# Adjacency words turned into bytes by the transfer, issued by Pool, into 36 byte buffers

## The chip, the cores and the metric

The kernel runs on one core of a Trainium2 chip. The metric is the device time of one execution in microseconds.

## The reference

Two graph layers over N = 8192 nodes with D = 128 features each. `adj` is an 8192 x 8192 int32 matrix of zeros and ones (one in about a thousand is set).

```python
h = relu(layernorm(x))
e = leaky_relu(h @ a[:d] + (h @ a[d:]).T, 0.01)
x = x + softmax(where(adj > 0, e, -9e15), axis=1) @ h
h = relu(layernorm(x))
x = x + (adj == 1) @ (h @ w1) + (adj == 2) @ (h @ w2) + (adj == 3) @ (h @ w3) + bias
```

The fast path of the kernel covers an adjacency of zeros and ones, so only `w1` counts; it checks the adjacency on the way, and a general path, not taken here, stands behind it.

## The kernel before, in words

The host lays the transposed adjacency out as `adjG`: for each of eight blocks of 1024 destination columns (`NB`, `WB`) and each group of four source tiles of 128 nodes, 128 rows of 4 x 1024 int32. The unit of work is half of such a group, two source tiles against one block: 128 partitions x 2048 words, 1 MB, each row 8 KB in one piece. There are 32 units in a block and 256 in all (`NU`). A unit is called n, its block i, its place in the block `pos`, its pair of source tiles p; `unit_order` gives p for each place.

**Prologue.** The x tiles are loaded, normalised and projected on the two halves of `a` in eight steps. Pool sums each step's h into `total` (L1025). VectorE bounds the scores, ScalarE takes exponentials (L964 to L966) and weighs the values (`weigh_values`, L942), Pool casts them to fp16 (L1028) and VectorE makes the low half (`value_tails`, L1211).

**First stage, the attention.** For each unit n, in this order:

- SP loads 1 MB of int32 into one of `RAW` = 6 raw buffers (L105). It has issued six before the loop; the load of n + 6 follows the conversion of n.
- ScalarE converts the words into bytes (`convert`, L893): fp8 2.0, whose byte is 64, for an edge, in one of `KEPT` = 12 byte buffers `a8`. The rest of ScalarE's work (`partial`, `root`, `norm`, `copy`, `heads`) stands between the conversions at fixed places of a block. `partial(i-1)` is at place 7 of block i and waits for TensorE's last direct unit of block i-1.
- SP stores the 256 KB of bytes to the scratch tensor `a8d` (L856), unless the unit is direct.
- VectorE makes two masks of 128 x 1024 from the bytes, the destination's `rise` and the source's `ranks` (L1094), into one of `MASKS` = 3 buffers `both`.
- TensorE does 48 matmuls with 128x129 outputs (`weigh`, L1359, L1361, L1363).

Behind a block, at places 2 and 4 of the next, VectorE does `finish` (it waits until TensorE has done the whole block, divides and adds x) and `measure`; ScalarE and TensorE turn and project the new rows (L1391, L1399) at places 14 and 16, and these are the values `vw` of the second layer for that block's nodes.

**Direct units.** In block i the values of blocks 0 to i-1 are there already, so for p < 4i the second layer's product is done at once from the bytes (`add_near`, L1381, eight matmuls 128x512 ahead of the unit's 48); VectorE checks these bytes (L1103). There are 4i such units in block i: 112 of 256. In block 1 they stand at places 19, 23, 27 and 31, in block 2 at 3, 7, 11 and so on, in later blocks spread evenly. The first direct unit of a block waits until ScalarE's `partial` has emptied the two banks.

**Second stage.** The other 144 units' bytes come back from `a8d` in loads of 512 KB a block (`LOADS`), through four places `again` (L875): three in the raw buffers, one in `both`. VectorE checks them (L1114), TensorE multiplies (L1409), and the sums are turned, added to x and stored.

All engines run programs written out in their order; waits are semaphores. A load waits for nothing but its own engine's place in the program and the semaphores named at it.

## Time and profile before

| what | value |
|---|---|
| median of the runs | 1306.3 us |
| the profiled execution's own time | 1306.03 us |
| its span | 1304.4 us |
| TensorE busy | 1234.8 us (95%) |
| VectorE busy | 921.1 us (71%) |
| ScalarE busy | 593.3 us (45%), of it conversions 479.2 us |
| Pool busy | 63.1 us (5%) |
| DMA | 378.24 MB, mean 290 GB/s |
| loads of the adjacency | 256 of 1024 KB, issued by SP |
| stores of bytes | 144 of 256 KB, issued by SP |

The span is the time from the first to the last instruction of the profiled execution. Busy time of an engine counts an instant once, though TensorE's matmuls overlap (a matmul's own 0.22 us is longer than the 0.058 us from one to the next). The page cuts the span into 40 slices of 32.6 us; a digit is the busy share in tenths. A row of the timeline reads: start, duration, engine, line, operation, tiles, and in brackets the idle time ahead of it with what ended it.

### The profile page before, as it was taken

The page shows a single profiled execution, that of the slowest core. Times are in us where ns is not written, and L with a number is a line of the kernel's source. Part 1 is how long each engine was busy: PE and PEld are TensorE (multiplying, and loading weights), DVE is VectorE, ACT ScalarE, POOL GpSimd, SP SyncE. Part 2 cuts the span into 40 slices and gives each one's busy share as a digit, 9 for nine tenths or more (in the row PEclk, how much of TensorE's full clock was granted, in tenths as well). Part 3 has the DMA queues.
Part 4 walks back from the last instruction along what each step waited for, and adds up shares of the span by engine and source line. Part 5 has one row for each costly group of instructions (what it writes and reads, how often), then busy time and mean ns, then how long its engine had stood idle before and what let it go on. Part 6 is the DMA issues. An engine that isn't in the chain of part 4 may idle for free.

```text
span 1304.4 us, 33507 instructions
## 1 busy us (share of the span) xinstructions
PE 1234.8 (95%) x14800; PEld 986.0 (76%) x14800; DVE 921.1 (71%) x1291; ACT 593.3 (45%) x536; POOL 63.1 (5%) x65
## 2 busy tenths in 40 slices
PE   4878979996999999999999999999999999999997
PEld 3878979995998898888888888888788654444443
DVE  6378898886879878977887788678766545564323
ACT  5777756655675576467357623762453010000000
POOL 3321100000000000000000000000000000000000
PEclk9999999998999999999999999999999999999999
DMA  9049999999999899789867966694664291973312
GB/s 324 17 170 420 420 418 414 419 418 421 350 405 418 346 364 420 300 294 422 357 259 282 420 259 257 255 419 181 233 231 182 69 367 57 332 281 137 140 54 67
DMA packets 91365, 378.24 MB, mean 290 GB/s; under 512 B 8576, under 2 KB 25024, under 8 KB 58448
## 3 DMA queue, kind: packets, MB, share of 16 engines
q1 hardware_dynamic: 76368, 348.19, 67.7%
q0 software_dynamic: 6400, 23.66, 5.2%
q10 hardware_dynamic: 8448, 4.20, 1.1%
q8 instruction: 118, 1.93, 0.6%
q14 instruction: 31, 0.25, 0.1%
HBM read 326.17 MB, written 49.84 MB: 288 GB/s over the span
## 4 chain that ended last, share of the span: by engine, by line
PE 76%; DMA 14%; DVE 4%; ACT 4%; issue 1%; SPq 0%; ACTq 0%; DVEq 0%
PE fp_bank L1409 18%; PE fp_bank L1381 14%; DMA fp_adj<-in_adjG 14%; PE fp_bank L1361 14%; PE fp_bank L1359 13%; PE fp_bank L1363 13%; ACT fp_a L893 2%; PE fp_bank L1457 1%; DVE fp_seen L1114 1%; PE fp_bank L1399 1%; DVE fp_both L1094 1%; ACT fp_values L952 1%; DVE fp_stats L1218 1%; PE fp_bank L1448 1%; PE fp_bank L1435 1%
## 5 line engine op out<-in xcount | busy, mean ns | idle before, releaser
L1094 DVE SCALAR_TENSOR_TENSOR fp_both<-fp_rise,fp_ranks,fp_a 128x1024 f32<-128x1024 f32 x512 | 633.5, 1282 | 182.4 <-issue 128.0
L1359 PE MATMUL fp_bank<-fp_ef,fp_both 128*128 128x129 f16 x4096 | 719.7, 220 | 19.8 <-DVE fp_ef L1211 13.6
L1361 PE MATMUL fp_bank<-fp_ef,fp_both 128*128 128x129 f16 x4096 | 720.0, 224 | 0.0
L1363 PE MATMUL fp_bank<-fp_ef,fp_both 128*128 128x129 f16 x4096 | 719.4, 219 | 0.0
L893 ACT ACTIVATE fp_a<-fp_adj 128x2048 fp8e4<-128x2048 int32 x256 | 479.2, 1906 | 142.4 <-DMA fp_adj<-in_adjG 133.4
L1359 PEld LDWEIGHTS fp_bank<-fp_ef,fp_both 128*128 128x128 f16 x4096 | 398.8, 97 | 35.4 <-issue 22.3
L1361 PEld LDWEIGHTS fp_bank<-fp_ef,fp_both 128*128 128x128 f16 x4096 | 401.3, 98 | 13.4 <-issue 0.3
L1363 PEld LDWEIGHTS fp_bank<-fp_ef,fp_both 128*128 128x128 f16 x4096 | 410.0, 100 | 0.0
L1381 PE MATMUL fp_bank<-fp_a,fp_values 128*128 128x512 fp8e4 x896 | 213.3, 381 | 11.2 <-ACT fp_part L906 11.2
L1409 PE MATMUL fp_bank<-fp_adj,fp_values 128*128 128x512 fp8e4 x832 | 184.8, 381 | 0.0
L1409 PEld LDWEIGHTS fp_bank<-fp_adj,fp_values 128*128 128x128 f16 x832 | 81.7, 98 | 95.3 <-issue 1.7
L1381 PEld LDWEIGHTS fp_bank<-fp_a,fp_values 128*128 128x128 f16 x896 | 83.3, 98 | 91.7 <-issue 13.1
L1114 DVE SCALAR_TENSOR_TENSOR fp_seen<-fp_adj,fp_seen 128x1024 int32<-128x1024 int32 x52 | 63.7, 1224 | 51.3 <-DMA fp_adj<-a_scratch 49.5
L1103 DVE SCALAR_TENSOR_TENSOR fp_seen<-fp_a,fp_seen 128x512 int32<-128x512 int32 x112 | 76.6, 684 | 0.0
L1409 PE MATMUL fp_bank<-fp_both,fp_values 128*128 128x512 fp8e4 x320 | 72.3, 379 | 0.0
L1409 PEld LDWEIGHTS fp_bank<-fp_both,fp_values 128*128 128x128 f16 x320 | 31.3, 98 | 38.0 <-issue 0.5
L919 ACT ACTIVATE fp_tmp<-fp_xin,fp_shift,fp_rstd 128x128 f32<-128x128 f32 x64 | 25.5, 480 | 64.4 <-DVE fp_shift L1158 64.4
L906 ACT ACTIVATE fp_part<-fp_bank,fp_bcol,fp_unscale 128x512 f32<-128x512 f32 x14 | 10.1, 771 | 64.4 <-PE fp_bank L1381 64.4
L911 ACT ACTIVATE fp_std<-fp_var 128x8 f32<-128x8 f32 x8 | 1.6, 204 | 80.2 <-DVE fp_var L1152 80.2
L1114 DVE SCALAR_TENSOR_TENSOR fp_seen<-fp_both,fp_seen 128x1024 int32<-128x1024 int32 x20 | 24.5, 1225 | 19.0 <-DMA fp_both<-a_scratch 18.2
L1457 PEld LDWEIGHTS fp_bank<-fp_aw,fp_hT 128*128 128x128 f32 x128 | 29.0, 332 | 9.6 <-ACT fp_hT L959 9.6
L1457 PE MATMUL fp_bank<-fp_aw,fp_hT 128*128 128x2 f32 x128 | 27.8, 340 | 8.4 <-ACT fp_hT L959 8.4
(116 smaller groups left out, 397.8 us busy)
## 6 DMA issues: line engine op xcount, KB each, us to landing
fp_adj<-in_adjG SPq DMA_DIRECT2D x256, 1024.0 KB, 14.5
a_scratch<-fp_a SPq DMA_DIRECT2D x144, 256.0 KB, 15.8
fp_adj<-a_scratch SPq DMA_DIRECT2D x52, 512.0 KB, 6.2
fp_both<-a_scratch SPq DMA_DIRECT2D x20, 512.0 KB, 6.5
fp_values<-in_x SPq DMA_DIRECT2D x8, 512.0 KB, 7.2
fp_xin<-in_x POOLq DMA_DIRECT2D x8, 512.0 KB, 6.0
x_scratch<-fp_xin POOLq DMA_DIRECT2D x8, 512.0 KB, 6.7
fp_ef<-x_scratch POOLq DMA_DIRECT2D x2, 2048.0 KB, 17.7
```

Of the source, the lines that this page charges most:

```text
L893: nc.scalar.activation(a8[:, n % KEPT, :], raw[:, n % RAW, :], ACT.Copy, scale=MARK, saturate=True).then_inc(kept, 1)
L919: nc.scalar.activation(tmp[:, t, :], xin[:, t, :], ACT.Relu, bias=shift[:, t:t + 1], scale=rstd[:, t:t + 1]).then_inc(normed, 1)
L952: nc.scalar.activation(h[:, t, 0:D], h[:, t, 0:D], ACT.Relu, bias=shift0[:, t:t + 1], scale=rstd0[:, t:t + 1]).then_inc(normed0, 1)
L1094: nc.vector.scalar_tensor_tensor(out=both[:, n % MASKS, jj, :, :].rearrange("p w k -> p (w k)").bitcast(F32), in0=rise[:, i % 2, :], scala ...
L1103: nc.vector.scalar_tensor_tensor(out=seen[:, 0:UNIT // 4], in0=a8[:, n % KEPT, :].bitcast(I32), scalar=OTHER_BITS, in1=seen[:, 0:UNIT // 4 ...
L1114: nc.vector.scalar_tensor_tensor(out=seen[:, :], in0=again[f % SLOTS][:, i % H, :, :].rearrange("p j w -> p (j w)") .bitcast(I32), scalar= ...
L1359: nc.tensor.matmul(acc(i, t), hi, ef[:, j, 0, :], start=fresh, stop=False, skip_group_check=True)
L1361: nc.tensor.matmul(acc(i, t), hi, ef[:, j, 1, :], start=False, stop=False, skip_group_check=True)
L1363: last = nc.tensor.matmul(acc(i, t), lo, ef[:, j, 0, :], start=False, stop=False, skip_group_check=True)
L1381: last = nc.tensor.matmul(near(half), vw[:, j, k, :], a8[:, n % KEPT, at:at + 512], start=(first and jj == 0 and k == 0), stop=False, skip ...
L1409: last = nc.tensor.matmul(chunk(c), vw[:, g * GT + jj, k2, :], again[f % SLOTS][:, k, jj, half * 512:(half + 1) * 512], start=(fresh and j ...
L1457: last = nc.tensor.matmul(bank[:, 2 + c % 2, 2 * t:2 * t + 2], hT[:, c % 2, t * P:(t + 1) * P], aw[:, :], start=True, stop=True)
```

## The change

The transfer itself turns each int32 word into a byte. Such a transfer has to be issued by Pool. The raw buffers and the conversions on ScalarE are gone; their space goes to 36 byte buffers (before: six raw of 8 KB a row and twelve of 2 KB; now 36 of 2 KB, the same 72 KB). An edge's byte is now 1, which as fp8 is 2 to the power -9; the constants follow. Up to `FLIGHT` = 12 loads are in flight, each with a semaphore of its own. The second stage's four places `again` and the partial sums move into the byte buffers.

```diff
-MARK = 2.0
-MARK_BYTE = 64.0
-RAW = 6
-KEPT = 12
+MARK = 2.0 ** -9
+MARK_BYTE = 1.0
+KEPT = 36
+FLIGHT = 12
+AGAIN_AT = 4
+PART_AT = 28
+CHORE_A = 42
+CHORE_B = 54
...
 # SP
-                for n in range(RAW):
-                    edges.load(sp, n)
                 for n in range(NU):
...
-                    sp.wait_ge(kept, n + 1)
-                    if n + RAW < NU:
-                        edges.load(sp, n + RAW)
                     if not direct(n):
+                        sp.wait_ge(adj_in[n % FLIGHT], in_by(n))
+                        if STORED_TO[n] > 1:
+                            sp.wait_ge(a8_out[n % FLIGHT], 16 * (STORED_TO[n] - 1))
...
 # ScalarE
-                def convert(n):
-                    act.wait_ge(adj_in[n % RAW], 16 * (n // RAW + 1))
...
-                    nc.scalar.activation(a8[:, n % KEPT, :], raw[:, n % RAW, :], ACT.Copy, scale=MARK,
-                                         saturate=True).then_inc(kept, 1)
...
-                convert(0)
-                convert(1)
                 act.wait_ge(bounded, 2)
...
-                    if n >= 2:
-                        convert(n)
...
 # Pool
+                def load(n):
+                    i, pos, p = UNITS[n]
+                    old = n - KEPT
+                    if n >= FLIGHT:
+                        pool.wait_ge(adj_in[n % FLIGHT], in_by(n - FLIGHT))
+                    if old >= 0:
+                        pool.wait_ge(masks_ready, 2 * (old + 1))
+                        if direct(old):
+                            pool.wait_ge(direct_done, DIRECT_TO[old])
+                            pool.wait_ge(checked, DIRECT_TO[old])
+                        pool.wait_ge(a8_out[old % FLIGHT], 16 * STORED_TO[old])
+                    pool.sem_inc(pool_step, 1)
+                    pool.dma_start(a8[:, n % KEPT, :].bitcast(U8),
+                                   adjG[i * NG + p // 2, :, p % 2 * 2:p % 2 * 2 + 2, :].rearrange("p t w -> p (t w)")
+                                   ).then_inc(adj_in[n % FLIGHT], 16)
...
+                    for n in range(4 * c, 4 * c + 4):
+                        load(n)
                 for g in range(NLC):
                     pool.wait_ge(weighted, (g + 1) * LC)
...
+                for n in range(32, NU):
+                    i, pos = (n - CHORE_A) // UB - 1, (n - CHORE_A) % UB
+                    if i >= 0 and pos == 0:
+                        keep(i)
+                    i, pos = (n - CHORE_B) // UB - 1, (n - CHORE_B) % UB
+                    if i >= 0 and pos == 0:
+                        fetch(i + 1)
+                    load(n)
...
 # VectorE's masks, and TensorE's add_near alike
-                    dve.wait_ge(kept, n + 1)
+                    dve.wait_ge(adj_in[n % FLIGHT], in_by(n))
```

`keep(i)` holds the three transfers a block that Pool issued before as well (`rise` for block i + 2, the store of the new rows, the store of the partial sums); they now stand between the loads.

On Pool, in the prologue, behind the first load of x for `finish`, before:

```order
14 L1006 DMA fp_xin<-in_x 128x8x128
15 L1022 COPY fp_part<-fp_values 128x1024
16 L1025 TENSOR_TENSOR fp_part<-fp_part,fp_values 128x1024 x7
17 L1028 CAST fp_ef<-fp_values 128x8x129
18 L1033 TENSOR_TENSOR fp_part<-fp_part 128x512
```

and now, with the semaphores that a load waits for (`fp_adj_in0` is that of loads 0, 12, 24 and so on):

```order
34 L997 DMA fp_a<-in_adjG 128x2048 [waits fp_adj_in10]
35 L997 DMA fp_a<-in_adjG 128x2048 [waits fp_adj_in11]
36 L1032 TENSOR_TENSOR fp_part<-fp_part,fp_values 128x1024 [waits fp_totalled,fp_norm_seen]
37 L997 DMA fp_a<-in_adjG 128x2048 [waits fp_adj_in0]
38 L997 DMA fp_a<-in_adjG 128x2048 [waits fp_adj_in1]
39 L997 DMA fp_a<-in_adjG 128x2048 [waits fp_adj_in2]
40 L997 DMA fp_a<-in_adjG 128x2048 [waits fp_adj_in3]
41 L1032 TENSOR_TENSOR fp_part<-fp_part,fp_values 128x1024 [waits fp_totalled,fp_norm_seen]
42 L997 DMA fp_a<-in_adjG 128x2048 [waits fp_adj_in4]
43 L997 DMA fp_a<-in_adjG 128x2048 [waits fp_adj_in5]
44 L997 DMA fp_a<-in_adjG 128x2048 [waits fp_adj_in6]
45 L997 DMA fp_a<-in_adjG 128x2048 [waits fp_adj_in7]
46 L1037 CAST fp_ef<-fp_values 128x8x129 [waits fp_weighted]
```

Four loads stand behind each of the eight sums, and all 32 ahead of the first cast of the values.

On ScalarE, where the prologue ends, before:

```order
32 L960 ACT_TABLE_LOAD
33 L960 ACTIVATE fp_warm<-fp_std 128x1
34 L893 ACT_TABLE_LOAD [waits fp_adj_in0]
35 L893 ACTIVATE fp_a<-fp_adj 128x2048
36 L893 ACTIVATE fp_a<-fp_adj 128x2048 [waits fp_adj_in1]
37 L964 ACT_TABLE_LOAD
38 L964 ACTIVATE fp_src<-fp_off 128x64 [waits fp_bounded]
39 L965 ACTIVATE fp_grown<-fp_off 128x64
```

and now:

```order
32 L941 ACT_TABLE_LOAD
33 L941 ACTIVATE fp_warm<-fp_std 128x1
34 L943 ACTIVATE fp_src<-fp_off 128x64 [waits fp_bounded]
35 L944 ACTIVATE fp_grown<-fp_off 128x64
36 L945 ACTIVATE fp_grown<-fp_srise 128x64
```

Two conversions and two table loads have gone from ahead of the exponentials; the 254 other conversions have gone from the loop over the units in the same way, so that `partial`, `root` and the others follow each other directly.

## Rows read from the trace of the kernel before

**Rows 1.** The page: span, busy time, and tenths in 40 slices.
```profile
span 1304.4 us, 33507 instructions
...
PE 1234.8 (95%) x14800; PEld 986.0 (76%) x14800; DVE 921.1 (71%) x1291; ACT 593.3 (45%) x536; POOL 63.1 (5%) x65
...
PE   4878979996999999999999999999999999999997
...
DMA  9049999999999899789867966694664291973312
```

**Rows 2.** Busy time by stretch, PE to POOL; clock, DMA share, GB/s.
```profile
20.00:32.00 12.00, 9.81 (x48) 9.41 (x48) 7.84 (x49) 8.24 (x22) 3.98 (x3) 1.00 1.01 419
40.00:60.00 20.00, 17.82 (x87) 17.42 (x86) 4.46 (x36) 14.29 (x34) 6.51 (x3) 1.00 0.00 0
...
100.00:140.00 40.00, 36.18 (x592) 35.57 (x589) 35.54 (x36) 31.36 (x37) 4.36 (x3) 0.96 1.02 419
...
340.00:400.00 60.00, 60.00 (x917) 55.49 (x915) 49.14 (x44) 41.44 (x25) 0.56 (x1) 1.00 1.00 394
```

**Rows 3.** Chain of waits from 340 us (start, us, what): block 2.
```profile
342.15 0.88 PE fp_bank L1391 x8
...
350.29 1.84 PE fp_bank L1399 x16
...
373.20 1.73 PE fp_bank L1381 x8
...
385.99 1.73 PE fp_bank L1381 x8
```

**Rows 4.** Chain of waits of the whole span: second stage's first matmuls.
```profile
1032.77 20.72 PE fp_bank L1409 x96
```

**Rows 5.** Waits from 76 to 311 us: us, times, longest.
```profile
ACT fp_a L893 <- DMA fp_adj<-in_adjG: 76.3, 53, 6.2
...
DVE fp_both L1094 <- ACT fp_a L893: 26.3, 27, 3.2
...
PE fp_bank L1359 <- DVE fp_ef L1211: 13.6, 7, 5.3
```

**Rows 6.** TensorE's instructions at four places (start, us, idle before).
```profile
76.58 0.27 PE L1359 MATMUL fp_bank<-fp_ef,fp_both 128*128 128x129 f16 x1 [5.32 <-DVE fp_ef L1211]
...
190.96 0.27 PE L1359 MATMUL fp_bank<-fp_ef,fp_both 128*128 128x129 f16 x1 [4.29 <-DVE fp_both L1094]
...
304.32 0.59 PE L1381 MATMUL fp_bank<-fp_a,fp_values 128*128 128x512 fp8e4 x1 [11.24 <-ACT fp_part L906]
...
319.20 0.38 PE L1381 MATMUL fp_bank<-fp_a,fp_values 128*128 128x512 fp8e4 x1
```

**Rows 7.** VectorE at the boundary of blocks 0 and 1.
```profile
183.43 0.16 DVE L1122 COPY fp_den<-fp_bank 128x6 f32<-128x6 f32 x1
...
188.34 4.86 DVE L1094 SCALAR_TENSOR_TENSOR fp_both<-fp_rise,fp_ranks,fp_a 128x1024 f32<-128x1024 f32 x4
...
195.49 9.65 DVE L1094 SCALAR_TENSOR_TENSOR fp_both<-fp_rise,fp_ranks,fp_a 128x1024 f32<-128x1024 f32 x8
```

**Rows 8.** All engines before the first masks.
```profile
62.20 3.71 ACT L893 ACTIVATE fp_a<-fp_adj 128x2048 fp8e4<-128x2048 int32 x2
...
65.14 0.20 DVE L1257 TENSOR_SCALAR fp_srise<-fp_z 128x64 f32<-128x64 f32 x1
...
67.22 0.26 ACT L964 ACTIVATE fp_src<-fp_off 128x64 f32<-128x64 f32 x1
```

**Rows 9.** DMA from 10, 200 and 1121 us: KB each, us to landing.
```profile
DMA packets 4180, 3.07 MB, mean 307 GB/s; under 512 B 114, under 2 KB 3980, under 8 KB 4115
...
fp_adj<-in_adjG SPq DMA_DIRECT2D x31, 1024.0 KB, 16.8
...
fp_a<-part_scratch POOLq DMA_DIRECT2D x1, 1536.0 KB, 23.1
```

**Rows 10.** Pool's instructions from 395 us.
```profile
398.26 0.56 POOL L1046 DMA_DIRECT2D fp_rise<-rise_scratch  x1 [66.62 <-DVE fp_both L1094]
```

More of the change, by code:

```diff
@@ L89 @@
 DIRECT_TO = list(itertools.accumulate(int(direct(n)) for n in range(NU)))
-STORED_TO = [sum(1 for m in range(n % KEPT, n + 1, KEPT) if not direct(m)) for n in range(NU)]
-class Adjacency:
-    def __init__(self, ph, adjG):
-        self.adjG = adjG
-        self.raw = ph.sb("adj", [P, RAW, UNIT], I32)
-        self.adj_in = [ph.sem(f"adj_in{b}") for b in range(RAW)]
-    def load(self, sp, n):
-        i, pos, p = UNITS[n]
-        sp.dma_start(self.raw[:, n % RAW, :],
-                     self.adjG[i * NG + p // 2, :, p % 2 * 2:p % 2 * 2 + 2, :].rearrange("p t w -> p (t w)")
-                     ).then_inc(self.adj_in[n % RAW], 16)
+STORED_TO = [sum(1 for m in range(n % FLIGHT, n + 1, FLIGHT) if not direct(m)) for n in range(NU)]
 class Phase:
@@ L744, in fast_layers @@
         ranks = ph.sb("ranks", [P, 2, NT])
-        edges = Adjacency(ph, adjG)
-        raw, adj_in = edges.raw, edges.adj_in
         a8 = ph.sb("a8", [P, KEPT, UNIT], F8)
@@ L780, in named @@
             return [ph.sem(n) for n in names]
-        a8_out = slots("a8_out", KEPT)
-        kept, masks_ready, masks_used, direct_done, checked = named(
-            "kept", "masks_ready", "masks_used", "direct_done", "checked")
+        a8_out = slots("a8_out", FLIGHT)
+        adj_in = [ph.pool_dma_sem(f"adj_in{b}") for b in range(FLIGHT)]
+        masks_ready, masks_used, direct_done, checked = named(
+            "masks_ready", "masks_used", "direct_done", "checked")
         weighed, fin, part_out, unseen = named("weighed", "fin", "part_out", "unseen")
@@ L1068, in _ @@
                         pool.wait_ge(checked, NDIRECT)
-                        for b in range(KEPT):
-                            pool.wait_ge(a8_out[b], 16 * max(STORED_TO[n] for n in range(b, NU, KEPT)))
+                        for b in range(FLIGHT):
+                            pool.wait_ge(a8_out[b], 16 * max(STORED_TO[b::FLIGHT]))
                     first = 0 if s else 1
```

65 lines of the change are left out of this document (34 added, 31 removed).

## The prediction

> **What bounds the kernel now.** I read the page first, then the stretches, then who waited for whom, and last single instructions at the places where TensorE stands still.
>
> TensorE is busy 1234.8 of 1304.4 us [rows 1]. A program that already keeps its main engine at 95% gives back little, so the question is where the other 5% lies. The slices of the page put it in the first quarter: there the DMA digit stands at 9 in slices 4 to 15 while PE shows 6 to 9; after that PE shows 9 to the end [rows 1]. The table by stretch says the same in numbers: from 100 to 140 us the DMA share is 1.02 at 419 GB/s and PE has 36.2 of 40 us; from 340 to 400 us PE has all of its time, though the DMA engines are still full [rows 2].
>
> How much is lost there can be counted. A unit (two source tiles against 1024 columns) is 48 matmuls on TensorE. In block 2 the eight-matmul group of a direct unit comes every 12.79 us (373.20, 385.99) and takes 1.73 us; between two of them lie four units, so one unit costs (12.79 - 1.73) / 4 = 2.765 us [rows 3]. TensorE begins unit 0 at 76.58 and the direct group of unit 71 at 319.20 [rows 6]: 242.6 us. The work in between is 71 x 2.765 = 196.3, five direct groups (units 51, 55, 59, 63, 67) 8.65, and one turn and projection 0.88 + 1.84 = 2.7 [rows 3]: 207.7 us. So 34.9 us are lost before 320 us. About 1.5 of them are unit 0 at half clock (its first matmul lasts 0.27 us and the ones behind it 0.32, against 0.22 at full clock), which any start pays. So 33.4 us is what a perfect supply could win before 320 us. Behind it hardly anything: from 340 us on PE is never idle in its row [rows 2]. And the second stage, from 1032.8 us, already runs at TensorE's rate: its first 96 matmuls take 0.216 us each [rows 4], and PE shows 9 to the end.
>
> Who holds TensorE up: ScalarE's conversion waits for the adjacency DMA (76.3 us in 53 waits), VectorE's masks for the conversion (26.3), TensorE for VectorE (13.6) [rows 5], and once 11.24 us for ScalarE's `partial` [rows 6]. The last is an order effect: `partial(1)` stands on ScalarE behind conversions which wait for DMA. The other large one, 4.29 us at 190.96 [rows 6], is the block boundary: VectorE does `finish(0)` from 183.43 to 188.34 [rows 7] with only three masks ahead.
>
> **The change, part by part.**
>
> *The traffic.* Before, a unit is a 1 MB load (1.049 MB) and, if not direct (144 of 256), a 256 KB store (0.262 MB): 3.1 us at 420 GB/s. TensorE wants one each 2.765 us in block 0. The new load reads the same 1.049 MB and writes a quarter. No row shows a DMA that casts. From below: if only the bytes written counted, it would take 0.262 / 0.42 = 0.62 us. If the bytes read count, at 419 GB/s (20 to 32 us, nearly adjacency loads alone [rows 2]), 2.5 us. From above: loads with short rows, the x tiles, run at about 290 GB/s (307 in the mean with some longer rows among them [rows 9]), which gives 3.6 us; the slowest Pool transfer in the trace, 1.5 MB in 23.1 us beside others [rows 9], would give 15. I take c = 2.5 us, the row it is nearest to: the same 8 KB rows of the same tensor. The ends stay for the range.
>
> *The depth.* Before, six raw buffers are full soon after 32 us and the DMA engines stand still: from 40 to 80 us they move nothing [rows 2]. Now 32 loads are issued while the layer norm runs, four behind each of Pool's eight sums. From about 17 us (x tiles landed) at 2.5 us each, unit 31 lands near 17 + 80 + 2 = 99 us, where TensorE is at unit 7. The stores (0.62 us) then come on top, and 1.25 us for each 512 KB transfer of x, `rise` and partial sums. At the end of block 1 (64 loads, 60 stores, 6 others) DMA stands at 17 + 160 + 37 + 7.5 = 222 us. TensorE: start 74.8, 1.5 of slow clock, then 88.5 for a block's 32 units, plus 4i direct groups and 2.7 of turn and projection in block i, plus the boundary stalls below: 165, 266, 373, 485, 604 and 730 us at the ends of blocks 0 to 5. The supply is 44 us ahead and the 36 buffers become the limit, not the rate. Everything in the 33.4 us that came from DMA goes.
>
> *ScalarE.* 256 conversions of 1.9 us (two in 3.71 [rows 8]) go. They are on the path at two places. Two of them stand from 62.20 to 65.91 before the exponentials, and a table load behind them; VectorE had the bounds ready at 65.14 + 0.20, so `src` starts at 65.4 in place of 67.22: 1.8 us [rows 8]. And the 11.24 us wait [rows 6] goes, since `partial(1)` can run as soon as TensorE has done unit 63.
>
> *Pool.* Issuing costs 0.56 us for a transfer of one piece a row [rows 10] and 0.90 for eight; 256 loads are 143 to 230 us of an engine that is 5% busy. Hidden, but with a new wait. Pool passes loads 12 to 31 only as the load twelve before has landed, and TensorE's first unit needs Pool's cast of the first values behind load 31, and VectorE's tail behind that. Load 19 lands at 17 + 20c + 2; with issue 0.6, Pool's cast 1.1 and VectorE's tail 1.2, TensorE can start at 22 + 20c = 72 us. The other chain gives 76.58 - 1.8 = 74.8. So it is hidden as long as c < 2.64: thin cover, and each 0.1 us beyond costs 2 us at the start (which a later lateness of DMA swallows).
>
> In the stretch where VectorE is busy 49 of 60 us [rows 2], Pool's DMA instruction at 398.26 lasts 0.56 us [rows 10], no longer than elsewhere. The Trainium skill (SBUF — State Buffer, "Who interferes with whom") says that a DMA issued by GpSimd can be starved of descriptors while VectorE holds the port pair the two share in its two-port modes. By that page's example (about 620 ns alone, 3100 beside a copy) an issue would take 3.1 us, longer than a unit, and the sum would lose some 10 us; by the row it loses nothing, and I go by the row.
>
> *VectorE.* A unit's masks take 2.40 us back to back (four units in 9.65 [rows 7]), so block 0 costs it 77 + 8 tails x 1.2 + 1 = 88 us, TensorE 88.5. It stays ahead by under 2 us, so Pool's casts, which now all fall beside the first masks, may cost 0 to 3 us; I take 0.5. The boundaries remain. Block 1: mask 34 cannot start before unit 31 is done, then `finish` 4.9 us and mask 35: 2.4 + 4.9 + 2.5 = 9.8 against three units 8.3, so 1.9 us with hand-over, and 1.6 more at unit 37, where `measure` (193.2 to 195.49) sits [rows 7]. Block 2, whose direct unit 67 covers the first of the two: 1.8. In all 5.8 us stay of the 33.4.
>
> *The rest.* SP's 144 stores now hang on landings and not on conversions; nobody on the path waits for them. The second stage's loads find their places free earlier than now, and its first waits are not TensorE's: 0. Checks and scales change constants only: 0.
>
> **Sum.** 33.4 - 5.8 + 1.8 = 29.4 us, from the profiled execution's own 1306.0 us: 1276.6. The median shown is 1306.3, so I say 1277.
>
> **The rivals.**
>
> *A, slower: the casting load runs below 325 GB/s.* Everything above rests on c. DMA reaches the end of block 4 at 17 + 160c + 74 (120 stores) + 22 (18 others) = 113 + 160c; TensorE wants to be there at 604, so up to c = 3.06 nothing is lost and from there each 0.1 costs 16 us. The gain of 29 us is gone at 3.24. At 3.6 (the x rows' 290 GB/s) the worst point is the end of block 5, 17 + 192 x 3.6 + 82 + 27 = 817 against 730: 87 us late, 1364 us. For it: packing four words into one is work that no row prices. Against: nothing in the rows but that read rate.
>
> *B, much slower: a load takes twice as long or more.* Either the casting path halves the rate or Pool's transfers carry a fixed time that twelve in flight don't hide. With c = 5 the first stage is DMA from end to end: 17 + 256 x 5 + 89 (144 stores) + 37 = 1423, then 7 us for the last unit and 271.6 of second stage, about 1700 us. For it: the 15 us a MB of Pool's slowest transfer [rows 9]. Against it: 31 loads in 100 us, each landing 16.8 us after its issue [rows 9], show that depth hides latency here. The Trainium skill (DMA: Bandwidth & Descriptors, "Anatomy of one DMA") fits a GpSimd-issued DMA as 2.0 us plus bytes over 436 GB/s, 4.4 us for 1 MB. If none of the 2.0 overlapped, that rule would give about 1550 us; no row here has two Pool loads of this size in flight.
>
> *C, the feed was not the cause.* If the stalls are VectorE's (three masks, `finish`, Pool beside it), the gain is the `partial` wait and the start: 11.2 + 1.8, 1293 us. The same figure comes from c = 3.15. Against: the stalls of block 0 follow a conversion which waits for DMA.
>
> **Chances.** Forecast (1270 to 1286) 0.53; C and what lies up to 1303 0.11; within 0.2% 0.02; A 0.15; B and worse 0.19.
>
> That is faster 0.64, same 0.02 (within 2.6 us, what can be told from no change here), slower 0.34. The range goes from 1266 (no boundary stall left, and the start at 72) to 1400, which takes in A; B stays out. The likeliest case's own range is 1270 to 1286.
>
> **What would show it.** Right: adjacency loads land every 2.5 us from 17 us on; TensorE starts near 75 us; no wait for `adj_in` behind it; the direct group of unit 67 follows unit 66 at once; ScalarE under 130 us busy; first stage ends near 1003. Wrong: DMA at 9 in all slices up to 900 us at under 330 GB/s; Pool's waits for `adj_in`, and TensorE starting later than 80 us (each us beyond 75 tells c = 2.64 + 0.05).

## The result and the profile after

| | before | after |
|---|---|---|
| median, us | 1306.11 (1304.31 to 1306.60, 4 runs) | 1293.21 (1292.90 to 1295.86, 4 runs) |
| ratio | | 0.9908, 95% interval 0.9891 to 0.9925 |
| span of the profiled execution | 1304.4 | 1291.5 |
| TensorE busy | 1234.8 | 1229.9 |
| ScalarE busy | 593.3 | 115.7 |
| Pool busy | 63.1 | 200.2 |
| first unit, first stage's end | 76.58, 1032.55 | 77.30, 1019.33 |

The change wins 12.9 us. The prediction said 29.4. The page of the kernel after, the same lines as [rows 1] and the issues of DMAs (KB each, median us to landing):

```profile
span 1291.5 us, 33495 instructions
...
PE 1229.9 (95%) x14800; PEld 982.5 (76%) x14800; DVE 927.7 (72%) x1291; ACT 115.7 (9%) x278; POOL 200.2 (16%) x321
...
PE   4869989979999999999999999999999999999997
...
DMA  9999999999999999999998888761100291963412
...
fp_a<-in_adjG POOLq DMA_DIRECT2D x256, 256.0 KB, 29.9
...
fp_xin<-in_x POOLq DMA_DIRECT2D x8, 512.0 KB, 12.1
x_scratch<-fp_xin POOLq DMA_DIRECT2D x8, 512.0 KB, 18.5
```

The hole in the DMA digits (the 0 and 4 of [rows 1]) is filled, and DMA is full to slice 21. TensorE's 6 of [rows 1], its tenth digit, is gone, but the ninth (258 to 291 us) is now a 7: one stall is left there. The last two rows are its trace: the x load took 6.0 us in the median before and the x store 6.7. From 200 to 300 us the DMA engines of the kernel before were full too (417 GB/s), and there one x load and one x store took:

```profile
fp_xin<-in_x POOLq DMA_DIRECT2D x1, 512.0 KB, 9.9
...
x_scratch<-fp_xin POOLq DMA_DIRECT2D x1, 512.0 KB, 8.8
```

The stretches of [rows 2] now:

```profile
20.00:32.00 12.00, 9.81 (x48) 9.41 (x47) 7.85 (x49) 8.24 (x22) 8.25 (x10) 1.00 1.06 107
40.00:60.00 20.00, 17.80 (x87) 17.41 (x87) 4.60 (x38) 14.21 (x34) 9.85 (x13) 1.00 1.06 107
100.00:140.00 40.00, 37.91 (x653) 37.65 (x654) 39.86 (x39) 0.00 (x0) 11.65 (x22) 1.00 1.06 189
340.00:400.00 60.00, 60.00 (x933) 55.17 (x930) 49.98 (x62) 1.44 (x2) 10.43 (x19) 1.00 1.06 181
```

For a transfer that casts, the last column counts the bytes written. 0.262 MB at 107 GB/s is 2.45 us a unit, with the DMA engines full (share 1.06), and 1.049 MB of words read in that time are 428 GB/s. A reader who takes 107 GB/s for the load on memory is wrong by a factor of four.

Who waited between 76 and 311 us, to be held against [rows 5] (TensorE also waited for VectorE's tails, 8.9 us in 3 waits):

```profile
POOL fp_a L997 <- DVE fp_both L1100: 78.6, 31, 4.4
POOL fp_a L997 <- DMA a_scratch<-fp_a: 62.4, 24, 2.8
...
PE fp_bank L1365 <- DVE fp_both L1100: 14.2, 5, 9.3
...
DVE fp_xin L1142 <- DMA fp_xin<-in_x: 9.1, 1, 9.1
```

No mask waits for adjacency any more: the waits of 76.3 and 26.3 us are gone. Pool's waits are those of a supply that has run ahead to the end of its 36 buffers: load n needs the buffer of unit n - 36. What frees that buffer last is the store of its bytes, also where the profile names VectorE's masks, as the first row does. For load 73, issued at 206.80, the masks of unit 37 were done at 188.8 and load 61 had landed at 202.7, but the store of unit 37 landed at 206.1; of loads 36 to 85 each one is issued within 1.5 us of that store's landing, but for the first four, which stand behind Pool's casts. In place of the waits that went stands one wait of VectorE for x. VectorE at that place, unit 67 (start, us, engine, line, operation, idle before):

```profile
276.56 0.20 DVE L1139 RECIPROCAL fp_inv<-fp_den 128x8 f32<-128x8 f32 x1
285.89 2.19 DVE L1142 SCALAR_TENSOR_TENSOR fp_xin<-fp_mean_h,fp_alone,fp_xin 128x128 f32<-128x128 f32 x8 [9.12 <-DMA fp_xin<-in_x]
...
290.06 2.47 DVE L1100 SCALAR_TENSOR_TENSOR fp_both<-fp_rise,fp_ranks,fp_a 128x1024 f32<-128x1024 f32 x2
```

TensorE there:

```profile
292.68 0.27 PE L1365 MATMUL fp_bank<-fp_ef,fp_both 128*128 128x129 f16 x1 [9.29 <-DVE fp_both L1100]
```

And Pool, which issued the x store of block 0 at 207.91 and the x load of block 1 at 245.42:

```profile
207.91 0.93 POOL L1009 DMA_DIRECT2D x_scratch<-fp_xin  x1
...
242.67 0.53 POOL L997 DMA_DIRECT2D fp_a<-in_adjG  x1 [1.46 <-DMA x_scratch<-fp_xin]
245.42 0.90 POOL L983 DMA_DIRECT2D fp_xin<-in_x  x1 [2.23 <-DMA a_scratch<-fp_a]
```

The store landed at 244.84 (36.9 us) and the load at 285.86 (40.4 us); `finish(1)` could begin at 276.77.

**Where TensorE's time goes.** For every kernel I took, unit by unit, the time from the start of a unit's last matmul to that of the next unit's, less the shortest time that the same unit had in any of the kernels. (A stall that all have is therefore in no column: 1.9 us at unit 35, 0.5 at unit 4.) The row of e8_half_words is of its one run. Us:

| kernel | first unit starts | units 1 to 31 | 35 to 38 | 39 to 66 | 67 to 70 | 71 to 255 | stage ends | median |
|---|---|---|---|---|---|---|---|---|
| before | 76.58 | 11.2 | 4.9 | 1.6 | 13.3 | 1.1 | 1032.55 | 1306.1 |
| after | 77.30 | 3.6 | 1.6 | 0 | 11.5 | 1.1 | 1019.33 | 1293.2 |
| e2_chores_early | 76.97 | 3.6 | 1.6 | 0 | 2.2 | 1.1 | 1010.36 | 1283.4 |
| e3_flight6 | 77.00 | 6.3 | 1.6 | 0 | 7.7 | 4.2 | 1020.79 | 1291.5 |
| e4_loads24 | 74.67 | 3.5 | 1.6 | 0 | 27.2 | 1.1 | 1032.61 | 1304.9 |
| e7_depth12 | 74.88 | 3.7 | 3.0 | 1.2 | 2.7 | 1.1 | 1010.82 | 1283.2 |
| g1_depth6 | 74.03 | 11.9 | 5.4 | 1.1 | 2.2 | 1.1 | 1020.71 | 1294.4 |
| e8_half_words | 74.47 | 3.9 | 1.6 | 0 | 2.2 | 1.1 | 1007.34 | 1281.1 |
| f1_early_heads | 77.21 | 0 | 1.6 | 0.1 | 2.2 | 1.1 | 1006.83 | 1280.7 |
| f2_combined | 73.96 | 0 | 1.6 | 0 | 2.2 | 1.1 | 1003.05 | 1276.8 |
| e1_x_on_act | 77.08 | 6.2 | 1.6 | 0 | 2.2 | 46.0 | 1056.91 | 1331.9 |
| g2_x_on_act | 77.37 | 6.0 | 1.6 | 0 | 2.2 | 1.1 | 1012.50 | 1286.0 |

(g1_depth6 has 1.2 more in units 32 to 34.) The second stage is 272.2 us after and was 271.9 before. So the change's gain is 7.6 (units 1 to 31) + 3.3 + 1.6 + 1.8 (units 67 to 70), less 0.7 at the start: 13.6 against 13.2 us in the stage's end, the rest being rounding and how long unit 0 is at half clock.

### The profile page after: what moved, and what is told of

It reads as the page before. It is cut to its first block, busy times and chain, and to the rows that moved or that the text cites. A ratio compares the mean times of both kernels' runs of the same rounds, so it can differ in the third digit from the quotient of the medians.

```text
span 1291.5 us, 33495 instructions
## 1 busy us (share of the span) xinstructions
PE 1229.9 (95%) x14800; PEld 982.5 (76%) x14800; DVE 927.7 (72%) x1291; ACT 115.7 (9%) x278; POOL 200.2 (16%) x321
## 4 chain that ended last, share of the span: by engine, by line
PE 74%; DMA 12%; SPq 7%; issue 3%; DVE 3%; POOL 1%; ACT 0%; POOLq 0%; DVEq 0%
PE fp_bank L1415 18%; PE fp_bank L1387 14%; PE fp_bank L1367 14%; PE fp_bank L1365 13%; PE fp_bank L1369 13%; SPq L844 7%; DMA fp_a<-in_adjG 4%; DMA fp_xin<-in_x 3%; DMA x_scratch<-fp_xin 3%; DMA a_scratch<-fp_a 2%; DVE fp_seen L1120 1%; PE fp_bank L1405 1%; DVE fp_both L1100 1%; PE fp_bank L1441 1%; POOL fp_a L997 0%
## 5 line engine op out<-in xcount | busy, mean ns | idle before, releaser
L997 POOL DMA_DIRECT2D fp_a<-in_adjG x256 | 135.9, 534 | 630.9 <-PE fp_bank L1387 263.5
L1387 PE MATMUL fp_bank<-fp_a,fp_values 128*128 128x512 fp8e4 x896 | 211.6, 379 | 0.0
L1415 PE MATMUL fp_bank<-fp_a,fp_values 128*128 128x512 fp8e4 x832 | 184.5, 381 | 0.0
L1415 PEld LDWEIGHTS fp_bank<-fp_a,fp_values 128*128 128x128 f16 x832 | 81.5, 98 | 95.1 <-issue 1.2
L1387 PEld LDWEIGHTS fp_bank<-fp_a,fp_values 128*128 128x128 f16 x896 | 83.0, 98 | 79.4
L1120 DVE SCALAR_TENSOR_TENSOR fp_seen<-fp_a,fp_seen 128x1024 int32<-128x1024 int32 x52 | 63.7, 1224 | 51.4 <-DMA fp_a<-a_scratch 49.6
L1336 DVE SCALAR_TENSOR_TENSOR fp_ef<-fp_bank,fp_unscale,fp_a 128x512 f32<-128x512 f32 x14 | 10.4, 750 | 32.4 <-PE fp_bank L1415 32.4
## 6 DMA issues: line engine op xcount, KB each, us to landing
a_scratch<-fp_a SPq DMA_DIRECT2D x144, 256.0 KB, 27.2
```

The costliest lines, as they stand in the source:

```text
L997: pool.dma_start(a8[:, n % KEPT, :].bitcast(U8), adjG[i * NG + p // 2, :, p % 2 * 2:p % 2 * 2 + 2, :].rearrange("p t w -> p (t w)")).then_ ...
L1120: nc.vector.scalar_tensor_tensor(out=seen[:, :], in0=again[f % SLOTS][:, i % H, :, :].rearrange("p j w -> p (j w)") .bitcast(I32), scalar= ...
L1387: last = nc.tensor.matmul(near(half), vw[:, j, k, :], a8[:, n % KEPT, at:at + 512], start=(first and jj == 0 and k == 0), stop=False, skip ...
L1415: last = nc.tensor.matmul(chunk(c), vw[:, g * GT + jj, k2, :], again[f % SLOTS][:, k, jj, half * 512:(half + 1) * 512], start=(fresh and j ...
```

## The experiments

All intervals are against the kernel before, run on the same chip beside them.

**e2_chores_early: Pool's x store, `rise` and partial-sum transfers nine loads earlier in its program, the x load ten.**

```diff
-CHORE_A = 42
-CHORE_B = 54
+CHORE_A = 33
+CHORE_B = 44
```

> Edit to the changed kernel: two numbers only. The store of a block's new rows moves nine loads up in Pool's program (CHORE_A 42 to 33) and the load of the next x ten up (CHORE_B 54 to 44); both stay in Pool's queue, behind as many loads as before. Theory Q: each of the two still takes 37 to 40 us, but the store is issued at about 181 us in place of 208 and the load at about 219 in place of 245, so x lands near 258, before finish(1) asks at 276.8; the wait of 9.1 us goes: 1282 to 1283 us. Theory R (DMA engines late as a whole): moving the place changes nothing that matters, 1291 to 1293. A third possibility: Pool now waits for finish itself and issues loads late; then waits for adj_in show up on TensorE or VectorE from block 5 on, and part of the gain is lost.

Measured: 1283.43 us (1281.94 to 1284.21), ratio 0.9829 (0.9812 to 0.9845). Pool issues the store at 180.37 and the load at 216.02; the load lands at 252.68, 24 us before `finish(1)` asks:

```profile
180.37 0.94 POOL L1009 DMA_DIRECT2D x_scratch<-fp_xin  x1
...
216.02 0.91 POOL L983 DMA_DIRECT2D fp_xin<-in_x  x1 [1.81 <-DMA a_scratch<-fp_a]
```

VectorE then goes straight on from 276.85 to 276.97:

```profile
276.85 0.20 DVE L1139 RECIPROCAL fp_inv<-fp_den 128x8 f32<-128x8 f32 x1
276.97 2.14 DVE L1142 SCALAR_TENSOR_TENSOR fp_xin<-fp_mean_h,fp_alone,fp_xin 128x128 f32<-128x128 f32 x8
```

Each transfer is as slow as it was (35.1 and 36.7 us); only its place is another. Two constants give back 9.8 us, 9.3 of them in the column of units 67 to 70. So the late x is the whole of that stall but for the 2.2 us that stay, and Theory R is out.

**e3_flight6: six loads outstanding in place of twelve, from load 38 on.**

```diff
                     if n >= FLIGHT:
                         pool.wait_ge(adj_in[n % FLIGHT], in_by(n - FLIGHT))
+                    if n >= 38:
+                        pool.wait_ge(adj_in[(n - 6) % FLIGHT], in_by(n - 6))
```

> The changed kernel with one more wait on Pool: from load 38 on it issues a load only when the load six before has landed, so six are outstanding in place of twelve; the chore places stay. Theory Q (x is late because its 512 KB transfers stand behind the loads outstanding on the same queue): the x store and the x load of block 1 take about 19 us each in place of 36.9 and 40.4, x lands near 250 us, the 9.12 us wait of finish(1) is gone, and the time is 1281 to 1286 us, while adjacency loads still land every 2.5 us (3.2 with stores). Rival D (the loads in flight feed the rate): with six the loads slow down below 2.5 us each, or Pool's own waits delay its other work, and the time is 1293 us or more. Rival S (Pool's order of work, not the queue, places x): with the chore still at load 74 the x store is issued later than 207.9, and the wait of finish(1) stays within 3 us of 9.

Measured: 1291.48 us (1291.07 to 1293.09), ratio 0.9893 (0.9877 to 0.9908). Theory Q's half on the queue was right and its time was not. The store takes 21.4 us in place of 36.9 and the load 20.8 in place of 40.4, so the delay does grow with the loads that stand ahead. But Pool:

```profile
221.94 0.94 POOL L1011 DMA_DIRECT2D x_scratch<-fp_xin  x1
...
262.79 0.53 POOL L999 DMA_DIRECT2D fp_a<-in_adjG  x1 [2.63 <-DMA fp_a<-in_adjG]
263.37 0.91 POOL L983 DMA_DIRECT2D fp_xin<-in_x  x1
```

The store is issued 14 us later, and the load 20 us behind the store's landing (243.3), since Pool now holds each load back by itself. X lands at 284.2 against 285.9. Loads that wait in the queue or loads that wait on Pool: the work ahead of x is the same. Rival S came true. Nearly all of its 4.2 us behind unit 70 in the table (1.1 in most kernels) stand at unit 99, the next boundary, where VectorE waits 1.53 us more for x, which lands at 393.88.

**e4_loads24: the last eight of the 32 early loads go behind Pool's casts.**

```diff
-                    for n in range(4 * c, 4 * c + 4):
+                    for n in range(3 * c, 3 * c + 3):
                         load(n)
 ...
-                for n in range(32, NU):
+                for n in range(24, NU):
```

> Edit to the changed kernel: three loads instead of four behind each of Pool's eight sums, 24 in all ahead of the casts; loads 24 to 31 follow behind the casts. Theory P (Pool stuck in its loads): in the changed kernel Pool passes load 31 at 71.0 us, because that one waits for load 19 to land, and its cast and two folds fall beside VectorE's first masks (4.95 us for two in place of 2.5). With 24 Pool is through near 58 us, casts at 69.3, as soon as the values are weighed; the folds still fall beside the first mask, so TensorE starts 1.0 to 1.5 us earlier, at about 76 in place of 77.3; 1291.5 to 1293 us. The loads 24 to 31 come about 30 us later than before, and TensorE at unit 24 (149 us) must not notice. If the depth of the lead matters (theory D), units 24 to 40 wait for adj_in and the time rises by 5 us and more.

Measured: 1304.87 us (1303.47 to 1306.41), ratio 0.9991 (0.9981 to 1.0001). The start is 2.6 us earlier, at 74.67, more than the 1.0 to 1.5 expected, and the gain of the whole change is gone, which neither theory had for its reason. VectorE waits 24.41 us at `finish(1)`:

```profile
298.76 2.19 DVE L1142 SCALAR_TENSOR_TENSOR fp_xin<-fp_mean_h,fp_alone,fp_xin 128x128 f32<-128x128 f32 x8 [24.41 <-DMA fp_xin<-in_x]
```

The chores are tied to the number of a load (74 for the store), that load is issued 16 us later, and x with it (store issued at 223.73). No mask waited for adjacency.

**e8_half_words: the cast reads 16-bit words of half the row.**

```diff
-  adjG[i * NG + p // 2, :, p % 2 * 2:p % 2 * 2 + 2, :].rearrange("p t w -> p (t w)")
+  adjG[i * NG + p // 2, :, p % 2 * 2:p % 2 * 2 + 1, :].rearrange("p t w -> p (t w)").bitcast(mybir.dt.int16)
```

> Edit to the changed kernel: each load reads the first 4 KB of a row as 2048 16-bit words in place of 8 KB as 2048 32-bit words, and writes the same 2048 bytes. It leaves half of the adjacency unread, so the output is not the reference's. It measures what sets the time of a casting load: 2.45 us each in the changed kernel. If the bytes read count, a load lands every 1.25 us; if the elements (or the bytes written) count, every 2.45 us as before. With 1.25 the queue of twelve also shortens to about 20 us, x lands in time for finish(1), and the time is about 1280 us; with 2.45 it stays at 1293.

Measured, one run: 1281.09 us. It leaves half of the adjacency unread. The same bytes are written:

```profile
20.00:32.00 12.00, 9.80 (x48) 9.40 (x47) 7.86 (x49) 8.23 (x22) 8.20 (x11) 1.00 1.10 190
...
fp_a<-in_adjG POOLq DMA_DIRECT2D x256, 256.0 KB, 5.7
...
fp_xin<-in_x POOLq DMA_DIRECT2D x8, 512.0 KB, 7.1
x_scratch<-fp_xin POOLq DMA_DIRECT2D x8, 512.0 KB, 7.2
```

190 GB/s in place of 107 with DMA full: a unit takes 1.38 us (0.262 MB at 190 GB/s) in place of 2.45. The elements and the bytes written are the same, so the bytes read set most of the time of a cast; exactly half would be 1.23. With the loads quick the x transfers take 7 us and the wait of `finish(1)` is gone, with the chores at their old places: a second way to take that stall away. TensorE starts at 74.47: Pool has issued load 31 before 60 us and begins its first cast at 68.15.

**e1_x_on_act: the x transfers on ScalarE's queue.** The x load and store are taken out of Pool's program and put into ScalarE's: `fetch(i)` behind `norm(i - 1)`, and the store here:

```diff
+                        if pos == 3:
+                            put(i - 1)
                         if pos == 2 + LEAD and i > 1:
                             partial(i - 1)
```

> Edit to the changed kernel: the eight loads of x for finish and the eight stores of the new rows are issued by ScalarE, on its own queue, instead of Pool's; rise, partial sums and the adjacency stay on Pool's. Theory Q (place in the queue): these transfers took 37 and 40 us because they stand behind twelve adjacency loads in Pool's queue; on a queue of their own they land within 15 us of issue, VectorE's wait of 9.1 us for x in finish(1) goes, unit 67's masks follow finish at once, and the first stage is 10 to 11 us shorter: 1282 us against 1293.2. Theory R (rate, the rival): the DMA engines as a whole are late in that stretch, whoever issues; x still lands 30 us and more after issue and the time stays at 1293 (within 2 us).

Measured: 1331.88 us (1330.47 to 1332.51), ratio 1.0201 (1.0184 to 1.0218): slower than before. X came in time (the stall of units 67 to 70 is 2.2 us), though the first transfers took 29.6 and 29.8 us and not the 15 expected, and 46 us are lost from unit 71 on. At the first direct units TensorE waits for `partial` (one of six such waits, 36.7 us in all):

```profile
640.19 3.21 PE L1389 MATMUL fp_bank<-fp_a,fp_values 128*128 128x512 fp8e4 x8 [7.16 <-ACT fp_part L900]
```

Behind the wait the granted clock is 0.58 (640.2 to 643.4 us), so the eight matmuls take 3.21 us in place of 1.73 [rows 3]: some 1.5 us more at each such place. `put` waits for VectorE's `finish`, and `partial`, for which TensorE waits, stands behind it on ScalarE. The edit made the very fault that it was to study.

**g2_x_on_act: the same with `put` behind `partial`.**

```diff
-                        if pos == 3:
-                            put(i - 1)
                         if pos == 2 + LEAD and i > 1:
                             partial(i - 1)
+                        if pos == 2 + LEAD:
+                            put(i - 1)
```

> e1_x_on_act with the x store put on ScalarE behind partial(i-1) in place of ahead of it. In e1_x_on_act TensorE waited 11.6 to 14.8 us at the first direct unit of blocks 3 to 7, since partial stood on ScalarE behind the wait for finish. Theory (that order was the loss, another queue for x is sound): these waits go, x lands in time for finish(1), 1283 to 1288 us, at least 44 us under e1_x_on_act. Rival (the x rows on their own queue disturb the loads, or ScalarE's queue is slow): the time stays over 1293 us.

Measured: 1285.97 us (1284.17 to 1286.22), ratio 0.9844 (0.9827 to 0.9860). Two lines are worth 45.9 us. The stall of `finish(1)` is gone, but this does not tell the queue from the place: ScalarE issues the store at 181.77 and the load at 211.40, as early as e2_chores_early does. (An estimate: with 29.5 us each from Pool's 207.91 on, x would land near 267, in time as well.) And the own queue is not quick. The x load takes 29.6 us (issued 211.40, landed 240.95), with these packets on Pool's queue (q0), SP's (q1) and ScalarE's (q10) in that stretch (packets, MB, share of the 16 DMA engines):

```profile
q0 software_dynamic: 1279, 2.44, 76.1%
q1 hardware_dynamic: 1281, 2.33, 23.3%
q10 hardware_dynamic: 1040, 0.52, 6.2%
```

The three queues pass nearly as many packets each, as if they took turns, and x goes in 1024 packets of 512 B: 64 for each DMA engine, 0.46 us a turn. So a queue of its own takes the twelve loads from ahead of x and puts a packet of a load (322 ns) beside each of its own. In the kernel before x stood on a queue of its own too, Pool's, beside SP's loads; it went there in 128 packets of 4 KB and took 9.9 us.

**e7_depth12: only twelve units ahead of the masks.**

```diff
+                    if n >= 12:
+                        pool.wait_ge(masks_ready, 2 * (n - 12 + 1))
 ...
-                    for n in range(4 * c, 4 * c + 4):
+                    for n in range(4 * c, min(4 * c + 4, 12)):
 ...
-                for n in range(32, NU):
+                for n in range(12, NU):
```

(and the chores at 16 and 28, where VectorE is at the same unit as before the change.)

> The changed kernel with only 12 loads ahead of the masks: load n waits until the masks of unit n-12 are made, 12 loads stand before the layer norm and the rest behind Pool's casts, and the chores stand at 16 and 28 so that they come when VectorE is at the same units as in the kernel before. What is removed is the depth of 36 buffers, with the cast in the transfer kept. Theory L (the lead counts): the DMA engines stand still from about 50 to 100 us, unit 12 lands near 104, and at 3.2 us a unit with stores against 2.8 wanted the lead of 11 us is used up near unit 45, so waits for adjacency loads come back in block 1: 1288 to 1300 us. Rival R (the traffic no longer counts once the raw store and conversion are gone): 1279 to 1286 us, with no wait for adjacency loads and a start near 74.7 us, since Pool then passes no landing before its first cast.

Measured: 1283.16 us (1282.33 to 1284.62), ratio 0.9828 (0.9813 to 0.9843). Rival R has the time, and not all of its reason. The DMA engines do stand idle (share 0.45 from 40 to 60 us) and masks do wait for adjacency again:

```profile
40.00:60.00 20.00, 17.81 (x87) 17.41 (x87) 4.62 (x38) 14.21 (x34) 6.52 (x3) 1.00 0.45 45
...
DVE fp_both L1102 <- DMA fp_a<-in_adjG: 15.5, 19, 4.2
```

TensorE felt 3.2 us of it (the columns from 1 to 70 together against e2_chores_early), and the start is 2.1 us earlier, since Pool passes no landing before its cast.

**g1_depth6: six units ahead, as deep as the raw buffers of the kernel before.** The edit of e7_depth12 with 6, the chores at 10 and 22, and four loads behind each of Pool's casts.

```diff
+                    if g:
+                        for n in range(4 * g + 2, 4 * g + 6):
+                            load(n)
-                for n in range(32, NU):
+                for n in range(34, NU):
```

> As e7_depth12 with 6 in place of 12: load n waits until the masks of unit n-6 are made, 6 loads stand before the layer norm, four more behind each of Pool's casts, the chores at 10 and 22 (VectorE is then at the same units as in e7_depth12). So adjacency is only as deep as the six raw buffers of the kernel before, but with the cast in the transfer and without the conversion. Theory L (the gain comes from the head start): 3.2 us a unit with stores against 2.8 wanted uses up six units' lead within block 0, VectorE waits for adjacency loads for 20 us or more between 76 and 311 us, and the time is 1288 to 1300 us. Rival R (the conversion and its ScalarE wait were the cost, not the depth): 1280 to 1285 us as e7_depth12, with at most 5 us more of waiting for loads.

Measured: 1294.41 us (1293.32 to 1295.07), ratio 0.9915 (0.9898 to 0.9931). Masks wait 22.8 us between 76 and 311 us, and in units 1 to 31 TensorE stalls 11.9 us, as in the kernel before (11.2), though no conversion stands between:

```profile
DVE fp_both L1105 <- DMA fp_a<-in_adjG: 22.8, 28, 2.8
```

Theory L came true in its time and its waits. So the head start was worth 11.2 us from six to twelve units, and nothing that can be measured from twelve to 36. One reserve: with six, Pool's casts lie between loads that wait for masks, and 9.1 us of TensorE's waits end with VectorE's tails. VectorE comes to those tails without a wait for the cast, late from its waits for loads, but the tail at 84.36 takes 2.80 us beside a cast in place of 1.22, so not all of the 11.9 need be DMA's.

**f1_early_heads: e2_chores_early, and ScalarE does seven of Pool's eight casts.**

```diff
+                    if g:
+                        act.wait_ge(weighted, (g + 1) * LC)
+                        nc.scalar.activation(ef[:, span(g), 0, :], h[:, span(g), :], ACT.Copy).then_inc(headed_act, 1)
```

> e2_chores_early with seven of Pool's eight casts of the first values given to ScalarE. In the changed kernel six of Pool's casts, back to back beside the first masks, come with masks of 2.06 us in place of 1.27 and with waits of VectorE's tails of 4.1 us in all in block 0. Theory H (Pool's casts slow VectorE and VectorE's tails wait for them): masks of units 1 to 8 take 1.3 us, TensorE loses under 1 us in block 0 in place of 4.1, 1279 to 1281 us. Rival N (the masks are slow for another reason, such as the loads that land beside them): masks stay at 2 us, and the time stays at 1283.

Measured: 1280.72 us (1280.33 to 1281.13), ratio 0.9811 (0.9798 to 0.9824). In the kernel after Pool casts six times in a row (first row) beside eight masks, two a unit (second row; the third has the least, median and longest of a mask in ns):

```profile
89.52 11.39 POOL L1037 CAST fp_ef<-fp_values 128x1032 f16<-128x1032 f32 x6
...
88.78 14.40 DVE L1100 SCALAR_TENSOR_TENSOR fp_both<-fp_rise,fp_ranks,fp_a 128x1024 f32<-128x1024 f32 x8
...
L1100 DVE SCALAR_TENSOR_TENSOR fp_both<-fp_rise,fp_ranks,fp_a x8: 1272/2063/2066, 88.8 to 101.9; 128x1024 f32<-128x1024 f32 x8
```

The six masks beside the casts take 2.06 us each, the two others 1.27; five of the casts take 2.04. Without Pool's casts four masks follow each other in 4.86 us:

```profile
88.69 4.86 DVE L1103 SCALAR_TENSOR_TENSOR fp_both<-fp_rise,fp_ranks,fp_a 128x1024 f32<-128x1024 f32 x4
```

The stalls of units 1 to 31 go from 3.6 to 0 and the stage ends 3.5 us sooner; the median falls by 2.7, between runs on two chips.

The two engines do not always share like this. In g2_x_on_act (also in e1_x_on_act and e3_flight6) the same six casts run at their own pace and one mask stands until the last is done, 7.39 us long (7.37 and 7.75 in the other two):

```profile
89.24 6.05 POOL L1044 CAST fp_ef<-fp_values 128x1032 f16<-128x1032 f32 x6
...
88.98 15.87 DVE L1102 SCALAR_TENSOR_TENSOR fp_both<-fp_rise,fp_ranks,fp_a 128x1024 f32<-128x1024 f32 x8
...
L1102 DVE SCALAR_TENSOR_TENSOR fp_both<-fp_rise,fp_ranks,fp_a x6: 1272/1272/7389, 89.0 to 101.1; 128x1024 f32<-128x1024 f32 x6
```

The eight masks then take 15.87 us in place of 14.40. These three kernels are the ones with 6.0 to 6.3 us of stall in units 1 to 31, in one piece at unit 5.

**f2_combined: f1_early_heads, and the start put in order.** Three loads behind each of Pool's sums, the two folds ahead of the first cast, the other eight early loads right behind that cast.

```diff
-                    for n in range(4 * c, 4 * c + 4):
+                    for n in range(3 * c, 3 * c + 3):
                         load(n)
+                for k in range(2):
+                    pool.wait_ge(totalled, NLC + k)
+                    ...
                 for g in range(NLC):
                     if g == 0:
                         pool.wait_ge(weighted, LC)
                         nc.gpsimd.tensor_copy(ef[:, span(g), 0, :], h[:, span(g), :]).then_inc(headed, 1)
+                        for n in range(24, 32):
+                            load(n)
```

> f1_early_heads and the start: three loads behind each of Pool's sums, the two folds of the totals ahead of the first cast, the last eight early loads behind that cast. Theory: TensorE starts at 74 to 75 us in place of 77.3, x for finish(1) lands in time, block 0 loses under 1 us: 1276 to 1279 us, what the prediction's sum said of the changed kernel. Rival: Pool's folds put off its first cast and the loads that come later delay the block's chores as in e4_loads24, and the time stays above 1280.

Measured: 1276.79 us (1276.70 to 1277.09), ratio 0.9781 (0.9768 to 0.9795), better than both kernels, and at the 1277 of the prediction's sum, which was meant for another program. VectorE and Pool at the start of the kernel after:

```profile
71.06 4.95 DVE L1100 SCALAR_TENSOR_TENSOR fp_both<-fp_rise,fp_ranks,fp_a 128x1024 f32<-128x1024 f32 x2 [0.19 <-DVE fp_rise L1283]
...
70.44 0.53 POOL L997 DMA_DIRECT2D fp_a<-in_adjG  x1 [1.96 <-DMA fp_a<-in_adjG]
70.96 1.07 POOL L1037 CAST fp_ef<-fp_values 128x1032 f16<-128x1032 f32 x1
71.99 2.94 POOL L1042 TENSOR_TENSOR fp_part<-fp_part 128x512 f32<-128x512 f32 x2
```

and in f2_combined, with the folds done at 60.6:

```profile
70.19 2.48 DVE L1105 SCALAR_TENSOR_TENSOR fp_both<-fp_rise,fp_ranks,fp_a 128x1024 f32<-128x1024 f32 x2 [0.19 <-DVE fp_rise L1290]
...
58.51 2.11 POOL L1041 TENSOR_TENSOR fp_part<-fp_part 128x512 f32<-128x512 f32 x2
68.49 1.06 POOL L1046 CAST fp_ef<-fp_values 128x1032 f16<-128x1032 f32 x1 [7.87 <-ACT fp_values L923]
```

The first unit's two masks take 2.48 us in place of 4.95, and TensorE starts 3.3 us sooner. In the kernel before they lay beside the folds alone, since Pool's cast was done when they began:

```profile
71.97 3.32 DVE L1094 SCALAR_TENSOR_TENSOR fp_both<-fp_rise,fp_ranks,fp_a 128x1024 f32<-128x1024 f32 x2 [0.19 <-DVE fp_rise L1277]
```

So of the 2.47 us, 0.84 are the folds' and 1.63 the cast's.

## Why the prediction was wrong, by its own steps

The sign, the cause and the sum of the stalls were right; 29.4 us of gain were to come and 12.9 came. By the columns of the table, in the order of the sum:

| step | forecast gain | measured after | f2_combined |
|---|---|---|---|
| start | 1.8 | -0.7 | 2.6 |
| block 0 (units 1 to 31) | 10.7 | 7.6 | 11.2 |
| units 35 to 38 | 3.3 | 3.3 | 3.3 |
| units 39 to 66 | 1.6 | 1.6 | 1.6 |
| units 67 to 70 | 11.5 | 1.8 | 11.1 |

(A row's forecast is the stall of before less what the prediction left standing there. They add up to 28.9; the other 0.5 is unit 4's, which the prediction counted as won and which every kernel keeps.)

*The traffic: right.* c was taken as 2.5 us and is 2.45. The bytes read set most of it (e8_half_words). Rivals A and B, which rest on a slower cast, are out. Of the loads the Trainium skill (DMA: Bandwidth & Descriptors, "Anatomy of one DMA") fits 2.0 us plus bytes over 436 GB/s each; here the first part is hidden with several in flight, the second is near the 428 GB/s of the row.

*The depth: right in its outcome, too large in its reason.* No mask or matmul waits for adjacency, as said, and the supply stays 50 us and more ahead in block 1; what bounds it there, the landing of the store of unit n - 36, the prediction did not name. e7_depth12 and g1_depth6 show where the worth lies: twelve units of head start are enough, six are not.

*ScalarE's wait: half right, and here the prediction failed.* That the 11.24 us wait [rows 6] goes came true; "Everything in the 33.4 us that came from DMA goes" did not: behind the wait that went, another stood at the same unit, 9.12 us of `finish(1)` for x. The failed step is Pool's. It was priced as an engine ("256 loads are 143 to 230 us of an engine that is 5% busy"), and the x transfers as volume ("1.25 us for each 512 KB transfer"). That they stand on Pool's queue behind twelve loads was left out. Numbers at hand would have told how long: with six buffers a load landed 16.8 us after its issue [rows 9], 2.8 us for each load in flight, and twelve at c = 2.5 with a 0.62 us store each make 12 x 3.1 = 37 us (36.9 and 40.4 measured). That this is too long takes two times from the trace of after: store and load of x one behind the other, 37 + 37 us from 208, end at 282, and `finish(1)` asks for x at 277. e2_chores_early (time moved, latency kept) and e8_half_words (latency gone, place kept) each take the stall away; e3_flight6 shows that fewer in flight is no cure, since x then waits on Pool itself. Of the 16.5 us between forecast and measured gain this step is 9.7. The Trainium skill (DMA: Bandwidth & Descriptors, "Two DMAs through the same engine are not ordered") says that within one queue of one DMA engine descriptors start in order; the 36.9 and 40.4 us agree.

*Pool beside VectorE: seen and priced too low.* It had 0.5 us; it cost 3.6 us in block 0, and it took the 2.5 us between the forecast start, 74.8, and the measured 77.30. Two things make up that difference. First, Pool's last sum stood behind loads that wait for landings, ran from 61.15 to 63.33 (before, it began at 54.67), and lay beside VectorE's bounds:

```profile
62.39 1.00 DVE L1248 TENSOR_SCALAR fp_nh<-fp_h2c 128x64 f32<-128x64 f32 x1
```

This took 0.19 us before, and 0.20 in e7_depth12 and e8_half_words, whose last sums are over by then. So `src` came 0.9 us sooner than before (66.32 against 67.22 [rows 8]) where 1.8 were forecast. Second, the cover that the prediction called thin was too thin: Pool passed its last landing at 70.44 and began the cast at 70.96, so that it lay beside the first masks, which took 4.95 us in place of 3.32. e8_half_words, where Pool has no landing to pass, began the cast at 68.15 and had masks of 3.33 us; e7_depth12, also without one, starts at 74.88, as forecast. The prediction asked only whether VectorE's tail would wait for the cast, and that it did not. Part of the price was in the trace of before: there the first two masks, beside the folds, took 3.32 us, where two took 2.40 elsewhere [rows 7]. The Trainium skill (SBUF — State Buffer, "Who interferes with whom") has the rule, in a line that the prediction did not use: a VectorE instruction with two inputs in SBUF contends with a Pool instruction that reads SBUF. The masks (two tensors from SBUF) beside the casts agree, 2.06 us against 1.27. The rule that the prediction did weigh, starved DMA issues, does not show: an issue takes 0.53 us in the mean (0.56 in [rows 10]).

*The boundaries: right.* Of units 35 and 37 the prediction left 1.9 and 1.6 us, and so they are; the kernels after e2 have 2.0 at unit 69 where it said 1.8 at unit 67.

*Rival C* had the measured time, 1293 us, by luck and not by its reason: the feed was the cause of most of block 0's stalls (g1_depth6), and the missing 16 us are x (9.7), Pool's casts in block 0 (3.1), the start (2.5) and unit 4 (0.5). A number that fits does not prove the story that gave it.

*The tests set beforehand:* loads every 2.5 us, no wait for `adj_in` behind the start and ScalarE under 130 us came right; "TensorE starts near 75 us", "the direct group of unit 67 follows unit 66 at once" and "first stage ends near 1003" came wrong, and those three name the terms. In f2_combined the start is 73.96 and the stage ends at 1003.05.

What stays open: why Pool's casts and VectorE's masks go in turns in some kernels and one mask stands through all six casts in others. It is not that the first to begin goes on: the mask of 7.39 us began ahead of the first cast (88.98 against 89.24).

## What to carry to other kernels

When a stream of large transfers is moved to an engine's queue, price the latency of everything else that the engine issues: the loads in flight ahead of it times the time of one. Then ask whether a chain of two such transfers still ends before its reader, and place them by time, not by the number of a load, which shifts with the next edit. And where a removed wait stood, work out what arrives second at the same place before counting it as won. Last, a row of waits names one releaser of several: about half of the rows of Pool's loads 41 to 85 name VectorE's masks, which were done 10 us and more before.

## What the runs showed of the hardware

- The time of a transfer that turns int32 into bytes goes mostly by the bytes read: 2.45 us for 1.049 MB (428 GB/s) into 0.262 MB; with half the bytes read and as many written, 1.4 us.
- A 512 KB transfer of x took 3.9 to 9.9 us in the kernel before, on Pool's queue with the loads on SP's; 36.9 and 40.4 behind twelve casting loads on one queue, 21 behind six, and 29.6 on ScalarE's queue beside them, where it went in 1024 packets and the queues passed nearly as many packets each.
- A mask on VectorE (`rise` and bytes of 128x1024) takes 1.27 us alone (1.20 from one to the next) and 2.06 beside Pool's casts; a cast then takes 2.04 us against 1.06 alone. In three kernels six casts kept their 1.06 and one mask took 7.4 to 7.8 us.
